# Row maxima of attention scores turned and added to Q pair by pair, between the scores of the next pair of heads

### What does this kernel compute?

```python
def _L1_attn_ref(x, qkv_w, qkv_b, out_w, out_b):
    N_HEADS = 8
    b, s, d = x.shape            # s = 367, d = 128
    h = N_HEADS
    c = d // h                   # 16
    factor = 1.0 / jnp.sqrt(jnp.asarray(c, dtype=x.dtype))
    qkv = x @ qkv_w.T + qkv_b
    qkv = qkv.reshape(b, s, h, 3, c)
    q, k, v = (qkv[..., 0, :], qkv[..., 1, :], qkv[..., 2, :])
    scores = jnp.einsum('bshc,bthc->bhst', q, k) * factor
    attn = jax.nn.softmax(scores, axis=-1)
    ctx = jnp.einsum('bhst,bthc->bshc', attn, v).reshape(b, s, d)
    return ctx @ out_w.T + out_b
```

### Which lines change?

Step `maxT` becomes `neg0` to `neg3` and `maxT0` to `maxT3`, one for each pair of heads. DVE negates a pair's maxima as soon as its 6 are there. PE turns them after the score with number 10, 16 or 22 (of 24), DVE adds them to Q after the maximum of that number. The last pair is turned after the first three of the second scores. Which PSUM bank an item goes to, and what has to be over before, is now read from one table, `bank_plan()`, that counts scores, turns and second scores in one sequence. The wait for a pair's sums stands ahead of the first second score that uses them. The order lists of all four engines are new. The diff, with the lists cut to the first two batches' attention:

```diff
@@ order list "tensor", batches 0 and 1 (old, then new) @@
-        b0.s2/1 b0.s3 b0.s3/1 b0.s4 b0.s4/1 b0.s5 b0.s5/1 b0.s6 b0.s6/1 b0.s7 b1.qk1 b0.s7/1 b0.s8 b1.qk1/k
-        b1.qk2 b0.s8/1 b0.s9 b0.s9/1 b0.s10 b0.s10/1 b0.s11 b1.qk2/k b0.s11/1 b1.qk3 b1.qk3/k b1.values b0.maxT
-        b0.st0 b0.st0/1 b1.s0 b1.s0/1 b0.st0/2 b0.st1 b0.st1/1 b0.st1/2 b0.st2 b0.st2/1 b0.st2/2 b0.st3 b1.s1
-        b0.st3/1 b0.st3/2 b1.s1/1 b1.s2 b0.st4 b0.st4/1 b1.s2/1 b0.st4/2 b1.s3 b1.s3/1 b1.s4 b0.av0 b0.av0/1
-        b1.s4/1 b1.s5 b1.s5/1 b0.av0/2 b0.st5 b1.s6 b1.s6/1 b0.st5/1 b1.s7 b0.st5/2 b0.st6 b1.s7/1 b1.s8
...
+        b0.s2/1 b0.s3 b0.s3/1 b0.s4 b0.s4/1 b0.s5 b0.maxT0 b1.qk1 b1.qk1/k b1.qk2 b0.s5/1 b0.s6 b0.s6/1 b0.s7
+        b1.qk2/k b0.s7/1 b0.s8 b0.maxT1 b0.s8/1 b0.s9 b0.s9/1 b0.s10 b1.qk3 b1.qk3/k b1.values b0.s10/1 b0.s11
+        b0.maxT2 b0.s11/1 b0.st0 b0.st0/1 b0.st0/2 b0.maxT3 b0.st1 b0.st1/1 b0.st1/2 b0.st2 b0.st2/1 b1.s0
+        b1.s0/1 b0.st2/2 b0.st3 b0.st3/1 b1.s1 b0.st3/2 b1.s1/1 b0.st4 b0.st4/1 b1.s2 b1.s2/1 b0.st4/2 b1.s3
+        b0.av0 b0.av0/1 b1.s3/1 b1.s4 b1.s4/1 b0.av0/2 b1.s5 b0.st5 b1.maxT0 b0.st5/1 b1.s5/1 b1.s6 b0.st5/2
+        b0.st6 b1.s6/1 b0.st6/1 b1.s7 b1.s7/1 b0.st6/2 b0.st7 b1.s8 b1.maxT1 b0.st7/1 b0.st7/2 b1.s8/1 b1.s9
+        b1.s9/1 b0.av1 b0.av1/1 b0.av1/2 b1.s10 b1.s10/1 b0.ctx b1.s11 b1.maxT2 b0.ctxT b1.s11/1 b1.st0 b1.st0/1
...
@@ order list "vector", batches 0 and 1 (old, then new) @@
-        b1.bias b1.turn1 b0.qk3 b0.values b0.s0 b0.s0/1 b0.s1 b0.s1/1 b0.s2 b0.s2/1 b0.s3 b0.s3/1 b0.s4 b0.s4/1
-        b0.s5 b0.s5/1 b0.s6 b0.s6/1 b0.s7 b1.qk0 b0.s7/1 b0.s8 b0.s8/1 b0.s9 b0.s9/1 b0.s10 b0.s10/1 b0.s11
-        b0.s11/1 b1.qk1 b0.maxT b0.maxT/0 b0.maxT/1 b0.maxT/2 b0.maxT/3 b1.qk2 b1.qk3 b1.values b1.s0 b1.s0/1
-        b1.s1 b1.s1/1 b1.s2 b1.s2/1 b1.s3 b1.s3/1 b1.s4 b1.s4/1 b1.s5 b1.s5/1 b1.s6 b1.s6/1 b1.s7 b1.s7/1 b1.s8
-        b1.s8/1 b1.s9 b1.s9/1 b1.s10 b1.s10/1 b1.s11 b1.s11/1 b1.maxT b1.maxT/0 b1.maxT/1 b1.maxT/2 b1.maxT/3
-        b0.ctx b0.proj b0.norm2 b0.scale2 a2.window a2.clamp c0.router c0.x_low c0.top2 c0.rank a2.norm1
...
+        b0.qk2 b1.turn1 b0.qk3 b0.values b0.s0 b0.s0/1 b0.s1 b0.s1/1 b0.s2 b0.s2/1 b0.neg0 b0.s3 b0.s3/1 b0.s4
+        b0.s4/1 b0.s5 b0.maxT0 b1.qk0 b0.s5/1 b0.neg1 b0.s6 b0.s6/1 b0.s7 b0.s7/1 b0.s8 b0.maxT1 b0.s8/1 b1.qk1
+        b0.neg2 b0.s9 b0.s9/1 b0.s10 b0.s10/1 b0.s11 b0.maxT2 b0.s11/1 b0.neg3 b1.qk2 b0.maxT3 b1.qk3 b1.values
+        b1.s0 b1.s0/1 b1.s1 b1.s1/1 b1.s2 b1.s2/1 b1.neg0 b1.s3 b1.s3/1 b1.s4 b1.s4/1 b1.s5 b1.maxT0 b1.s5/1
+        b1.neg1 b1.s6 b1.s6/1 b1.s7 b1.s7/1 b1.s8 b1.maxT1 b1.s8/1 b1.neg2 b1.s9 b1.s9/1 b1.s10 b1.s10/1 b0.ctx
+        b1.s11 b1.maxT2 b1.s11/1 b1.neg3 b1.maxT3 b0.proj b0.norm2 b0.scale2 a2.window a2.clamp c0.router
+        c0.x_low c0.top2 c0.rank a2.norm1 a2.scale1 c0.combT a2.turn1 b1.ctx c0.bias b1.proj b1.norm2 c0.e0
...
@@ -221,13 +221,30 @@
         return b * self.per
 
 
-def st_bank(i):
-    return (1 + i) % 3 if i < ST_FREE else 1 + i % 2
-def before_in_bank(i):
-    return max(j for j in range(i) if st_bank(j) == st_bank(i))
+def bank_plan():
+    items = []
+    for u in range(24):
+        items.append(("s", u))
+        if u in TURN_AFTER:
+            items.append(("max", TURN_AFTER.index(u)))
+    items += [("st", 0), ("st", 1), ("st", 2), ("max", 3)] + [("st", i) for i in range(3, 24)]
+    bank, before, last = {}, {}, {}
+    at = 0
+    for item in items:
+        at = (at + 1) % 3
+        if at == 0 and item in BANK_0_IS_FOR_AV:
+            at = 1
+        bank[item], before[item] = at, last.get(at)
+        last[at] = item
+    before["av"] = last[0]
+    return bank, before
+TURN_AFTER = (10, 16, 22)
+BANK_0_IS_FOR_AV = {("st", i) for i in range(CH * (AV_AFTER + 1), CH * NH)}
+BANK, BEFORE = bank_plan()
@@ signals of a lane @@
-            l.m_ready = sig("m_ready", 1)
+            l.m_ready = sig("m_ready", 4)
@@ TensorE, attention of the second layer @@
                     mm = pe.matmul(tm(0, l.P)[:, c, :], chunk(l.XFb, c), w("v"), start=True, stop=True)
                 mm.then_inc(l.v_mm.sem, 1)
 
-                for s in range(12):
-                    yield f"b.s{s}"
-                    for u in (2 * s, 2 * s + 1):
-                        if u % 2 == 1:
-                            yield f"b.s{s}/1"
-                        h, c = divmod(u, CH)
-                        if u == 0:
-                            pe.wait_ge(l.presets.sem, 2)
-                            pe.wait_ge(l.qk_full.sem, l.qk_full.through(n))
-                        if u == 2:
-                            pe.wait_ge(l.v_out.sem, l.v_out.through(n))
-                        if u >= 3:
-                            pe.wait_ge(l.s1_max.sem, l.s1_max.at(n, u - 2))
-                        if c == 0 and h % 2 == 0:
-                            pe.wait_ge(l.q_out.sem, l.q_out.at(n, h + 2))
-                            pe.wait_ge(l.k_out.sem, l.k_out.at(n, h // 2 + 1))
-                        pe.matmul(l.P[0:TP, (1 + u) % 3, 0:NT], chunk(l.Q[:, h // 2, :], c), l.KZ[:, h, :],
-                                  start=True, stop=True).then_inc(l.s1_mm.sem, 1)
-                yield "b.maxT"
-                pe.wait_ge(l.m_ready.sem, l.m_ready.through(n))
-                for p in range(4):
-                    if p == 3:
-                        pe.wait_ge(l.q2_out.sem, l.q2_out.at(n, 1))
+                def wait_bank(item):
+                    kind, j = BEFORE[item]
+                    if kind == "s":
+                        pe.wait_ge(l.s1_max.sem, l.s1_max.at(n, j + 1))
+                    elif kind == "max":
+                        pe.wait_ge(l.q2_out.sem, l.q2_out.at(n, j + 1))
+                    else:
+                        pe.wait_ge(l.exp1.sem, l.exp1.at(n, j + 1))
+                def score(u):
+                    yield f"b.s{u // 2}" + "/1" * (u % 2)
+                    h, c = divmod(u, CH)
+                    if u == 0:
+                        pe.wait_ge(l.presets.sem, 2)
+                        pe.wait_ge(l.qk_full.sem, l.qk_full.through(n))
+                    if u == 2:
+                        pe.wait_ge(l.v_out.sem, l.v_out.through(n))
+                    if u >= 3:
+                        wait_bank(("s", u))
+                    if c == 0 and h % 2 == 0:
+                        pe.wait_ge(l.q_out.sem, l.q_out.at(n, h + 2))
+                        pe.wait_ge(l.k_out.sem, l.k_out.at(n, h // 2 + 1))
+                    pe.matmul(l.P[0:TP, BANK["s", u], 0:NT], chunk(l.Q[:, h // 2, :], c), l.KZ[:, h, :],
+                              start=True, stop=True).then_inc(l.s1_mm.sem, 1)
+                def turn_max(p):
+                    yield f"b.maxT{p}"
+                    pe.wait_ge(l.m_ready.sem, l.m_ready.at(n, p + 1))
+                    wait_bank(("max", p))
                     for c in range(CH):
-                        mm = pe.transpose(chunk(l.P[:, (1 + p) % 3, :], c),
+                        mm = pe.transpose(chunk(l.P[:, BANK["max", p], :], c),
                                           l.M[:, c, 2 * p:2 * p + 2, :].rearrange("p h d -> p (h d)"), identT)
                     mm.then_inc(l.mT_mm.sem, 1)
 
+                def for_exp(i):
+                    h, k = divmod(i, CH)
+                    yield f"b.st{h}" + f"/{k}" * (k > 0)
+                    wait_bank(("st", i))
+                    if i % 6 == 0:
+                        pe.wait_ge(l.q2_out.sem, l.q2_out.at(n, i // 6 + 1))
+                    pe.matmul(l.P[0:keys(k), BANK["st", i], 0:NT], chunk(l.KZ[:, h, :], k, keys(k)), l.Q2[:, h // 2, :],
+                              start=True, stop=True).then_inc(l.st_mm.sem, 1)
                 def attend(q):
 
-                    pe.wait_ge(l.exp1.sem, l.exp1.at(n, ST_FREE if q == 0 else CH * NH))
-                    if q > 0:
+                    yield f"b.av{q}"
+                    pe.wait_ge(l.exp1.sem, l.exp1.at(n, CH * 4 * (q + 1)))
+                    if q == 0:
+                        wait_bank("av")
+                    else:
                         pe.wait_ge(l.ct_out.sem, l.ct_out.at(n, q))
                     for k in range(CH):
                         if k > 0:
@@ -892,23 +928,16 @@
                                            start=(k == 0), stop=(k == CH - 1), skip_group_check=True)
                     mm.then_inc(l.av1_mm.sem, 1)
 
-                for h in range(NH):
-                    yield f"b.st{h}"
-                    for k in range(CH):
-                        if k > 0:
-                            yield f"b.st{h}/{k}"
-                        i = CH * h + k
-                        if i == 0:
-                            pe.wait_ge(l.q2_out.sem, l.q2_out.through(n))
-                        if i >= 3:
-                            pe.wait_ge(l.exp1.sem, l.exp1.at(n, before_in_bank(i) + 1))
-                        pe.matmul(l.P[0:keys(k), st_bank(i), 0:NT], chunk(l.KZ[:, h, :], k, keys(k)), l.Q2[:, h // 2, :],
```

(92 more changed lines are left out.)

71 lines of the change are left out of this document (40 added, 31 removed).

### What did one profiled run look like?

One profiled execution on the slowest core, in us unless ns is written; L12 is line 12 of the kernel. 1 busy time (PEld: TensorE's weight loads), 2 busy tenths in 40 slices (PEclk: granted clock), 3 DMA queues, 4 the chain that ended last, 5 costly groups with the idle time before them and its releaser, 6 DMA issues.

```text
span 346.8 us, 5322 instructions; the slowest of 8 cores (342.2 to 346.8 us)
## 1 busy us (share of the span) xinstructions
PE 310.0 (89%) x1964; PEld 252.0 (73%) x1964; DVE 215.3 (62%) x637; ACT 185.5 (53%) x387; POOL 79.9 (23%) x106
## 2 busy tenths in 40 slices
...
## 3 DMA queue, kind: packets, MB, share of 16 engines
...
## 4 chain that ended last, share of the span: by engine, by line
PE 59%; DVE 23%; ACT 8%; POOL 3%; DMA 2%; issue 2%; SPq 1%; DVEq 0%
PE PC L993 7%; DVE MX L1357 6%; PE P L906 5%; PE P L742 5%; PE P L890 4%; ACT ET L1112 3%; PE P L681 3%; PE P L867 3%; PE P L752 3%; PE P L993 3%; DVE KZ L1341 3%; PE P L682 3%; PE P L683 3%; PE P L708 3%; PE P L780 2%; DMA XX<-in_x 2%
## 5 line engine op out<-in xcount | busy, mean ns | idle before, releaser
L1357 DVE TENSOR_REDUCE MX<-P 124x1 f32<-124x367 f32 x96 | 44.4, 530 | 2.4 <-PE P L867 2.1
L1112 ACT ACTIVATE ET<-P 124x372 f32<-124x372 f32 (+1 forms) x96 | 39.8, 496 | 6.6 <-PE P L906 5.3
L993 PE MATMUL PC<-W,G 128*124 128x128 f32 x288 | 37.4, 273 | 0.3 <-ACT G L1141 0.3
L993 PEld LDWEIGHTS PC<-W,G 128*124 128x124 f32 x288 | 35.9, 186 | 2.0 <-ACT G L1141 1.1
L1141 ACT ACTIVATE G<-PC,C 128x372 f32<-128x372 f32 x48 | 26.9, 574 | 17.3 <-PE PC L683 17.1
L906 PE MATMUL P<-Q,KZ 128*124 128x372 f32 (+1 forms) x96 | 32.5, 394 | 2.4 <-DVE Q L1368 1.3
L867 PE MATMUL P<-KZ,Q 128*124 128x372 f32 x96 | 32.3, 406 | 0.1
L607 POOL TENSOR_TENSOR smA<-smA,POWER 124x3 f32<-124x3 f32 (+1 forms) x12 | 12.2, 1021 | 83.0 <-DVE smA L1264 59.5
L641 POOL TENSOR_TENSOR smB<-smB,POWER 124x3 f32<-124x3 f32 x8 | 7.2, 897 | 97.1 <-DVE smB L1173 97.1
L1446 DVE SCALAR_TENSOR_TENSOR HC<-PC,CB,HC 124x128 f32<-124x128 f32 x72 | 20.7, 344 | 12.1 <-PE PC L993 11.7
L906 PEld LDWEIGHTS P<-Q,KZ 128*124 128x124 f32 (+1 forms) x96 | 16.5, 183 | 15.9 <-ACT ET L1112 10.1
...
## 6 DMA issues: line engine op xcount, KB each, us to landing
...
```

Source lines behind the costliest of these rows:

```text
L993: mm = pe.matmul(tm((e + 1) % 2, k.PC)[:, c, :], chunk(k.G1[:, (2 * e + j) % 4, :], c), w("w2", 2 * e + j), start=(j == 0), stop=(j == 1))
L1112: s.activation(l.ET[0:rows, h % ET_HEADS, k, :], l.P[0:rows, st_bank(i), 0:NT], ACT.Exp, scale=FACTOR).then_inc(l.exp1.sem, 1)
L1357: v.tensor_reduce(l.MX[:, u // CH, u % CH:u % CH + 1], l.P[0:TP, (1 + u) % 3, 0:L], AX.X, ALU.max)\
```

### What were the times without the change?

| | before |
|---|---|
| time, median of 3 (lowest to highest) | 348.73 us (347.13 to 349.69) |
| the profiled execution's own time | 348.63 us |
| its span on the slowest core | 346.8 us (all cores 342.2 to 346.8) |
| PE busy | 310.0 us (89%) |
| DVE busy | 215.3 us (62%) |
| ACT busy | 185.5 us (53%) |
| POOL busy | 79.9 us (23%) |
| row maxima, L1357, DVE | 96 instructions, 44.4 us, 530 ns each |
| exponentials, L1112, ACT | 96 instructions, 39.8 us, 496 ns each |
| second scores, L906, PE | 96 instructions, 32.5 us |
| first scores, L867, PE | 96 instructions, 32.3 us |
| transposes of the maxima, L876, PE | 48 instructions, 269 ns each |
| adds to Q, L1368, DVE | 16 instructions, 535 ns each |
| the chain that ended last | PE 59%, DVE 23%, ACT 8%, POOL 3% |

### Faster or slower?

Run time went up by 1.2%.

The changed kernel took 352.39 us (median of 8 runs, 350.51 to 354.08), the kernel before 348.65 us (8 runs, 347.13 to 349.69). The ratio is 1.0122, 95% interval 1.0098 to 1.0145: slower by 1.2%, about 4 us.

The account below looks back on a forecast made before the run. The prediction took VectorE to set the pace where the change acts, its block before the exponentials being exposed. Saving 0.9 us in each of four batches, 3.6 us, gave 345.1 us; it predicted 345.3 us, range 341 to 349.5.

Parts of the forecast that it names:

- the sum: Start of the exponentials in attention: 0.9 us saved in each of four batches, 3.6 us, giving 345.1 us.
- VectorE's block between maxima and exponentials: Batch 0, behind the last maximum, hidden under nothing: KZ pair 1.22 us, negation 0.19, idleness 0.63, four adds 1.90.
- work between the maxima: Between a batch's maxima, where VectorE is full: three adds, 1.43 us, and three negations, 0.57 us, come in.
- The net: Saving up to the first exponential: batch 0 0.8 us; batch 1 1.6 us, less up to 0.9 us for context work.
- its 4.57 us: Batch 0: time from the start of the KZ pair behind the last maximum to the first exponential at 110.08 us.
- The rival that was named: Mid-score turns stall the maxima behind each add, 12 more negations, no gain at the exponentials: 354.2 us; slower chance 0.12.
- 16 of 0.2 us: The rival's stalls of maxima behind adds in the middle of the scores: 16 of 0.2 us, 3.2 us.
- The 0.12 for slower by over 1%: Whole kernel: chance 0.12 of slower by over 1%, beside 0.45 for faster by over 1% and 0.43 within 1%.

### Why was the prediction wrong?

**The main cause.** The kernel became slower because ScalarE's new order list puts the tanh of batch 1 behind eight activations of batch 0, in the first layers, far ahead of the changed code. Moving this one step in the kernel before made it slower by 1.8% (354.80 us): TensorE waited 6.40 us instead of 1.30 us for batch 1's rows. Moving it back in the changed kernel, which had a wait of 3.03 us there, took the wait away and made it faster by 5.1 us (by the ratios), to 347.60 us, level with the kernel before (ratio 0.9975). With the whole front of the lists (all that stands ahead of batch 0's first scores) put back to the old order the changed kernel took 345.78 us (ratio 0.9918), less than the kernel before.

**The step that failed** was the sum: 0.9 us saved in each of four batches, 3.6 us, so 345.1 us. It priced one block of the attention and took the rest of the kernel as unchanged, though the diff replaced the order lists of all four engines. The sum had no term for them. In the first layers alone, ahead of the changed code, the median of the eight cores lost 3.6 us (batch 0's first row maximum at 96.14 instead of 92.53 us); on the time of the slowest core that part of the lists was worth 7.1 us (352.39 us with the new one, 345.78 us with the old one, by the ratios 1.0122 and 0.9918). The whole diff has the tanh of batch 1 in another place of ScalarE's list; the lists printed with the change are cut to the attention and don't reach back to it. The wait that this makes could have been estimated from the trace of before: eight activations that start every 0.51 us are 4.1 us, and TensorE already waited 1.30 us for batch 1's rows, together 5.4 us; in the kernel before with only this step moved the wait was 6.40 us.

**What was right.** The prediction said that VectorE's block between maxima and exponentials is exposed, and that the change takes it off. From the last maximum to the first exponential the four batches needed 4.60, 4.10, 4.43 and 3.33 us before and 0.03, -0.34, 0.44 and 0.09 us after (median core). It also said that most of this comes back as work between the maxima: the 24 maxima of a batch, with what stands between them, lasted 4.8, 3.6, 3.5 and 2.4 us longer.

**What was mis-sized.** The net, from a batch's first maximum to its first exponential, worked out from the traces:

| batch | before, us | changed, us | saved | forecast |
|---|---|---|---|---|
| 0 | 16.65 | 16.83 | -0.18 | 0.8 |
| 1 | 16.81 | 16.01 | 0.80 | 0.7 |
| 2 | 20.17 | 19.71 | 0.46 | 0.9 |
| 3 | 15.22 | 14.35 | 0.87 | 0.9 |

That is 1.95 us; the prediction worked out 0.8 and 0.7 us for the first two batches and took 0.9 us for all four, 3.6 us. Batch 0 brought nothing for two reasons. The first is a wait between its maxima that the sum did not have. It let 3.2 us be added there (1.22 us for the pair of instructions that write a part of batch 1's keys into KZ, 1.43 for three adds, 0.57 for three negations), and 4.8 us were. In the timeline of the changed kernel:

```profile
105.62 0.54 DVE L1383 TENSOR_REDUCE MX<-P 124x1 f32<-124x367 f32 x1 [1.44 <-PE P L891]
...
109.44 1.21 DVE L1370 SCALAR_TENSOR_TENSOR KZ<-QKR,C,QKF 64x372 fp32r<-64x372 f32 x2
```

TensorE's new list has three projections of batch 1, nine matmuls from 102.13 us on, between the first turn and the next score, and VectorE waits 1.44 us for that score.

The second is that VectorE's block wasn't what ended last. In the timeline of the kernel before:

```profile
106.81 0.57 ACT L1092 ACTIVATE QKR<-P,C 128x372 fp32r<-128x372 f32 x1 [1.05 <-DVE KZ L1341]
...
108.19 0.58 ACT L1093 ACTIVATE QKF<-P,C 128x372 f32<-128x372 f32 x1
...
108.79 1.28 ACT L1112 ACT_TABLE_LOAD   x1
```

The copies of batch 1's Q and K on ScalarE wait for the last KZ pair that VectorE has ahead of the exponentials. From its end at 106.73 us ScalarE copied until 108.77 us and loaded the table until 110.07 us; the first exponential started at 110.08 us, 3.35 us behind the KZ pair. In the changed kernel it started 3.34 us behind the same pair (109.44 + 1.21 = 110.65, exponential at 113.99 us). The prediction put the start down to the adds, but the last 3.3 of its 4.57 us ScalarE was filling on its own. The Trainium skill, ScalarE: Activation LUTs, section "What ACT_TABLE_LOAD costs", gives about 1283 ns for the load, and the rows agree (1.28 us); it adds about 1380 ns of drain for a switch to another set, of which these rows show nothing, as the load starts 0.02 us behind the last copy and the exponential 0.01 us behind the load.

**The rival that was named**, maxima that stall behind each turn so that the time rises to 354.2 us, had the right side and the wrong place: with only the front put back, and the turns in their new lists, the kernel took 345.78 us, a gain. The 0.12 for slower by over 1% was too low, as nothing in it allowed for a list gone wrong elsewhere. Stalls between the maxima there were, but not 16 of 0.2 us: in batch 0 it was the one wait of 1.44 us. And the turns put into the old lists did cost 2.9% (358.58 us), in part for a reason near it: the last turn waits for ScalarE, and VectorE stood 3.54 us behind it. The old code, with one block of negations, turns and adds, put into the new lists behind the old front cost 3.0% (360.00 us). So the gain of 0.8% belongs to the turns and the new order of the rest together.

**Still open** is 2.0 us between the changed kernel with only the tanh moved back (0.9975) and the one with the whole old front (0.9918). They don't arise in the front, where the median core of the first is 0.9 us earlier (first maximum at 90.62 against 91.52 us).
